# Two relational layers of a graph network: scaled rows stored one strip earlier, and statistics placed behind the next strip's bias addition

**Profile.** The page is one execution under the profiler, slowest core; times in us unless marked ns, Lnnn a source line. Parts: engine busy times, 40 slices in busy tenths (PEclk is TensorE's granted clock), DMA queues, the critical chain, the costliest instruction groups (busy, mean ns, idle before and its releaser), DMA issues. The chain is left out here.

```text
span 3444.9 us, 90805 instructions
## 1 busy us (share of the span) xinstructions
PE 2975.5 (86%) x27040; PEld 1853.9 (54%) x27068; DVE 2577.1 (75%) x7869; ACT 1780.2 (52%) x5112; POOL 2051.0 (60%) x2081
## 2 busy tenths in 40 slices
PE   5684849839999999997899999999799998898887
PEld 4573638825555555554455555555455555455554
DVE  4647979957777777875788888888755554788887
ACT  3240014414444444443677777777633333688777
POOL 0077720047666766663776667667377776666664
PEclk9999965569999999998999999999899999899999
DMA  0000030036666656665455555555466665677776
GB/s 16 1 3 2 2 103 2 3 86 177 171 169 169 172 167 167 174 175 138 122 149 148 144 146 147 144 146 145 111 163 177 176 177 155 183 203 203 196 201 170
DMA packets 342363, 456.79 MB, mean 133 GB/s; under 512 B 83868, under 2 KB 311893, under 8 KB 341717
## 3 DMA queue, kind: packets, MB, share of 16 engines
q1 hardware_dynamic: 276405, 333.18, 31.0%
q0 software_dynamic: 65824, 121.94, 16.8%
HBM read 317.78 MB, written 136.92 MB: 132 GB/s over the span
## 5 line engine op out<-in xcount | busy, mean ns | idle before, releaser
L2836 PE MATMUL r_ps_h<-r_sel,r_y 128*128 128x384 bf16 x2620 | 737.8, 332 | 36.5 <-DVE r_y L2617 32.0
L2726 ACT ACTIVATE r_y<-r_yt,n_rw 128x128 f32<-128x128 f32 (+1 forms) x1310 | 440.1, 392 | 527.6 <-DVE r_yt L2596 207.4
L2549 POOL DMA_INDIRECT r_xg<-in_x,n_idx x524 | 519.9, 992 | 240.1 <-issue 235.5
L2549 POOL DMA_INDIRECT r_xg<-dram_h,n_idx x524 | 506.7, 967 | 219.7 <-issue 212.1
L2836 PEld LDWEIGHTS r_ps_h<-r_sel,r_y 128*128 128x128 bf16 x2620 | 257.8, 98 | 379.4 <-DVE r_y L2617 187.7
L3006 POOL DMA_INDIRECT k_xg<-dram_hs,n_gi x328 | 316.2, 964 | 195.8 <-PE k_ps_h L3213 92.7
L2836 PE MATMUL r_ps_h<-r_sel,r_yr 128*128 128x384 bf16 x1310 | 432.1, 330 | 0.0
L3006 POOL DMA_INDIRECT k_xg<-dram_x,n_gi x328 | 320.8, 978 | 140.1 <-issue 94.9
L2609 DVE TENSOR_SCALAR r_sel<-n_iota,n_rw 128x384 bf16<-128x384 f16 x1310 | 387.8, 345 | 0.0
L1555 POOL DMA_INDIRECT dram_slots<-b_recs,b_rowi x196 | 215.0, 1097 | 225.5 <-DVEq L1679 163.4
L2615 DVE TENSOR_TENSOR r_yr<-r_y 128x384 f32<-128x384 f32 (+1 forms) x524 | 253.3, 483 | 98.2 <-ACT r_y L2726 78.6
(11 more groups left out here) (382 smaller groups left out, 6438.8 us busy)
## 6 DMA issues: line engine op xcount, KB each, us to landing
r_xin<-in_xt SPq DMA_DIRECT2D x131, 192.0 KB, 2.5
r_cb<-dram_crow SPq DMA_DIRECT2D x131, 192.0 KB
dram_h1t<-r_hc SPq DMA_DIRECT2D x131, 192.0 KB, 2.5
dram_h<-r_outb SPq DMA_DIRECT2D x131, 192.0 KB
r_xin<-dram_h1t SPq DMA_DIRECT2D x131, 192.0 KB, 2.5
dram_x<-r_outb SPq DMA_DIRECT2D x131, 192.0 KB
k_xin<-dram_x SPq DMA_DIRECT2D x131, 192.0 KB
dram_hs<-k_outb SPq DMA_DIRECT2D x131, 192.0 KB
```

What stands on the lines that cost most here:

```text
L2549: G.indirect_dma_start(to_, None, gathered[0:sh.N, :], bass.IndirectOffsetOnAxis(ap=at, axis=0)) \
L2726: ins = C.activation(y[0:n, q, c, :], yt[0:n, q % 2, c, :], ACT.Copy, scale=at_of(rw, j)[0:n, TILES + c:TILES + c + 1])
L2836: ins = M.matmul(acc, piece, sel[:, h, c, :], start=False, stop=c == last_tile and k == 2)
```

**Timings so far.**

- Time: 3441.41 us, median of 3 runs (3434.63 to 3442.63)
- The profiled execution: 3446.62 us, span 3444.9 us
- Busy share of the span: PE 86%, PEld 54%, DVE 75%, ACT 52%, POOL 60%
- Busy in 1050 to 1250 us (first layer): PE 188.59, DVE 152.88, ACT 94.66, POOL 135.90 us; PEclk 0.97, DMA share 0.61
- Busy in 1850 to 2100 us (second layer): PE 241.48, DVE 220.97, ACT 185.10, POOL 172.65 us; PEclk 1.00, DMA share 0.51

**Reference program.**

```python
for l in range(N_LAYERS):                      # 2
    W, b = (rgcn_weights[l], rgcn_biases[l])
    agg = segment_sum(output[srcs], seg, num_segments=2 * R * n).reshape(2 * R, n, -1)
    hidden = output @ W[-1] + b[-1]
    for r in range(R):                         # 9
        for inv in (0, 1):
            s = r + R * inv
            msum = agg[s] @ W[s] + count[s] * b[s]
            hidden = 2.0 * (hidden + msum) / cnt[s]
    if l + 1 < N_LAYERS:
        hidden = relu(hidden)
    output = hidden
x = layernorm(x + output)
```

**Modification.** In the first layer, SyncE's step j stores the scaled hidden rows of strip j-1, where it was strip j-2, and then loads the scales of strip j+3, where it was j+2, into the tile that strip j-1 has left. Both now come ahead of the store of the output rows of strip j-2, which stays. In the second layer, VectorE's three statistics instructions of strip j-1 go from behind the residual addition to behind the bias addition of strip j+1, directly ahead of the aggregation that reads them.

```diff
--- before.py
+++ after.py
@@ -2514,14 +2514,15 @@
                         load_ysp(j + QUAD, q)
                         load_c9(j + QUAD, q)
                         load_own(j + QUAD, q)
+                    if not last and (whole or j >= 1):
+                        k, qk = j - 1, (q - 1) % QUAD
+                        sp.wait_ge(hc_sb, j)
+                        sp.sem_inc(carried, 1)
+                        store_hc(k, qk)
+                        if whole or k + QUAD < NS:
+                            load_cb(k + QUAD, qk)
                     if whole or j >= 2:
                         k, qk = j - 2, (q - 2) % QUAD
-                        if not last:
-                            sp.wait_ge(hc_sb, j - 1)
-                            sp.sem_inc(carried, 1)
-                            store_hc(k, qk)
-                            if whole or k + QUAD < NS:
-                                load_cb(k + QUAD, qk)
                         sp.wait_ge(out_sb, j + 1)
                         sp.sem_inc(carried, 1)
                         move_rows(sp, sh, to, outb[:, qk, :], k, True, st_out[qk])
@@ -2529,11 +2530,11 @@
                             load_res(k + QUAD, qk)
 
                 each_strip_of(sp, sh, step)
+                if not last:
+                    sp.wait_ge(hc_sb, NS)
+                    sp.sem_inc(carried, 1)
+                    store_hc(NS - 1, (NS - 1) % QUAD)
                 for k in (NS - 2, NS - 1):
-                    if not last:
-                        sp.wait_ge(hc_sb, k + 1)
-                        sp.sem_inc(carried, 1)
-                        store_hc(k, k % QUAD)
                     sp.wait_ge(out_sb, k + 3)
                     sp.sem_inc(carried, 1)
                     move_rows(sp, sh, to, outb[:, k % QUAD, :], k, True, st_out[k % QUAD])
@@ -2634,13 +2635,13 @@
                     if not isinstance(j, int) or j >= 2:
                         v.wait_ge(out_sb, j + 1)
                     V.tensor_tensor(z[:, h, :], ps_o[:, 0:NSLOT], xres[:, q, :], ALU.add).then_inc(o_free, 1)
+
+                def variance(j, q):
+                    h = q % 2
                     v.wait_ge(o_free, j + 2)
                     for b in range(BL):
                         ins = V.bn_stats(stats[:, h, b, :], z[:, h, b * D:(b + 1) * D])
                     ins.then_inc(stat_sb, 1)
-
-                def variance(j, q):
-                    h = q % 2
                     v.wait_ge(stat_sb, j + 1)
                     v.sem_inc(passed, 1)
                     for b in range(BL):
```

**Outcome.** The edit saved 1.7% of the run time.

The changed kernel takes 3379.37 us, a median of 4 runs (3366.22 to 3384.75), against 3438.02 us for the kernel before (4 runs, 3434.52 to 3442.63). The ratio is 0.9828, with a 95% interval of 0.9803 to 0.9853: 59 us faster, near the forecast in all. The two layers share it quite otherwise than forecast.

The account below looks back on a forecast made before the run. With engines close together, the last wait in each of 131 strips was taken to set the change's worth. The layers' 37 + 26 = 63 us of 3441, shaded for other waits, gave 3385 us, range 3345 to 3422.

Parts of the forecast that it names:

- 37 us from the first layer: First layer, TensorE: gains 0.2 to 0.35 us in each strip, taken as 131 x 0.28 = 37 us.
- 26 us from the second: Second layer, earlier bias addition with the statistics moved behind it: 0.2 us a strip, 131 x 0.2 = 26 us.
- the wait for the broadcast scales would vanish: First layer, VectorE: scales issued 6.6 us sooner, so the wait, at most 3.2 us long (54.4 us in 67 strips), should vanish.
- the new semaphore wait costs nothing: First layer, SyncE: the new wait is free, as strip j-1's scaled row is made before strip j closes.
- The step that failed in the first layer: First layer, TensorE's product with the scaled own rows: waits of 23.4 and 37.1 us, priced at 0.28 us a strip.
- the bias addition would start about 0.37 us sooner: Second layer, VectorE: moved ahead of the 0.68 us statistics, the bias addition starts about 0.37 us sooner.
- the statistics would fill VectorE's 0.60 us of idle time: Second layer, VectorE: the moved statistics fill the 0.60 us idle before the remainder, but the aggregation's wait is no longer covered.
- 0.2 us a strip would be left over as a gain: Second layer: after VectorE's wait of some 0.2 us for the product, a gain of 0.2 us a strip, 26 us.
- The other side that was named: Both layers: crowded transfers leave the first without gain, the second loses at most 26 us: 3467 us; chance of slower 0.04.
- Its other half: Second layer, VectorE: an exposed 0.2 us a strip lengthens it by at most 131 x 0.2 = 26 us.

**Why the total came out as forecast, and neither of its two terms did.**

The forecast was 3385 us; 3379.37 us was measured, 59 us (1.7%) under the kernel before. It summed 37 us from the first layer and 26 us from the second and shaded the sum. Measured in the traces, the first layer gave 69.9 us and the second lost 3.5 us. The total was near by luck: one term was too small by 33 us, the other too large by 30 us.

**Main cause: the scales are loaded one strip earlier.** The prediction said that the wait for the broadcast scales would vanish, since they come a strip sooner and the longest wait was 3.2 us. That step was right. By the landing records of the first layer a load of the scales takes 3.7 us from the end of its issue to its landing in the median and 6.5 us at most before the change, and 3.9 and 6.5 us after it, so the transfer itself did not become faster. But before the change VectorE was ready for them 3.5 us after their issue in the median, and waited in 83 of 131 strips; after it, 9.1 us after, 8.3 us at the least, and it never waited. With SyncE's half of the change alone (store and load one strip earlier, the statistics in their old place) the kernel took 3378.37 us, ratio 0.9818; with nothing but the load moved, and the store of the scaled rows left in its old place, 3373.22 us, ratio 0.9794. Both have a first layer of 781.2 us, as with the whole change, where it had been 851.0 us. The earlier store is not needed for the gain. The prediction's remark that the new semaphore wait costs nothing also holds: SyncE's only wait from 850 to 1500 us is still the one for the closed strip.

**The step that failed in the first layer is its size.** The prediction took the price from TensorE's wait at its product with the scaled rows (23.4 us at the matmul, 37.1 us at the weight load, in 98 of 131 strips) and so came to 0.28 us a strip. The measured 69.9 us are 0.53 us a strip. The wait acts on another path, through VectorE's own order of work, which can be seen in one strip. The timeline of the kernel before:

```profile
1200.88 0.34 PE L2836 MATMUL r_ps_h<-r_sel,r_y 128*128 128x384 bf16 x1
...
1201.78 0.99 ACT L2726 ACTIVATE r_y<-r_yt,n_rw 128x128 f32<-128x128 f32 x3 [0.93 <-DVE r_yt L2595]
...
1205.05 0.56 DVE L2622 TENSOR_TENSOR r_xt<-r_xin,r_cb 128x384 f32<-128x384 f32 x1 [3.04 <-DMA r_cb<-dram_crow]
...
1205.53 0.55 DVE L2615 TENSOR_TENSOR r_yr<-r_y 128x384 f32<-128x384 f32 x1
...
1205.66 1.65 PE L2885 MATMUL r_ps_h<-r_xt,n_wself 128*128 128x384 f32 x2 [2.31 <-DVE r_xt L2622]
...
1206.72 0.10 PEld L2836 LDWEIGHTS r_ps_h<-r_sel,r_y 128*128 128x128 bf16 x1 [0.56 <-DVE r_y L2617]
...
1207.10 0.53 PE L2836 MATMUL r_ps_h<-r_sel,r_y 128*128 128x384 bf16 x1
```

VectorE takes its instructions in the program's order. While it stands before the scaled rows for 3.04 us, the remainder behind them (`r_yr`, the next step in splitting the rows into bf16 pieces) stands too, though ScalarE finished its input at 1202.77, and TensorE's scatter, which needs the remainder, comes later too. TensorE shows only a part of this as a wait at the product with the scaled rows; another part lies in its waits for the pieces, here over 850 to 1500 us (us in total, times, longest), before and after:

```profile
PEld r_ps_h L2836 <- DVE r_y L2617: 65.7, 98, 0.9
```

```profile
PEld r_ps_h L2837 <- DVE r_y L2618: 54.1, 107, 0.6
```

TensorE's clock adds to it. The scatter matmul took 0.34 us at 1200.88, ahead of the wait, and 0.53 us at 1207.10: after TensorE's pause the granted clock was at its lower level, 1.2 GHz, from 1205 to 1211 us. Over the first layer's 851.0 us the clock records show 30.7 us at that level before the change, and none after it; at half the rate that is worth 15 us at most.

The two shares can be told apart by cutting each strip at three of VectorE's instructions (sums over 130 strips, which together went from 857.4 to 787.0 us). From the bias addition to the remainder, where VectorE's wait for the scales lies, the sum fell from 292.2 to 234.7 us. From the last of the pieces to the next bias addition, a stretch of TensorE's work, it fell from 488.3 to 474.4 us. The short rest, remainder to last piece, stayed at 77 to 78 us. So some 57 us are the wait and some 14 us the clock. Three other kernels with the same late load bear this out: they spent 6.8, 6.8 and 23.9 us at the lower level, and their stretch of TensorE's work was 3.7, 3.9 and 10.2 us longer than in the changed kernel. The first of them, with only the statistics moved, had a first layer of 844.2 us, 63 us above the changed kernel's.

VectorE waited 69.5 us for the scales over the layer, and that this is nearly the measured gain of 69.9 us is a coincidence. With only the statistics moved it waited 71.4 us for a layer that was 63 us too long. The wait alone was worth some 57 us, since part of it had covered a wait for ScalarE, which now shows ahead of the remainder (850 to 1500 us, before and after):

```profile
DVE r_yr L2615 <- ACT r_y L2726: 2.5, 11, 0.4
```

```profile
DVE r_yr L2616 <- ACT r_y L2727: 20.0, 67, 0.4
```

**The second layer gained nothing, because VectorE's work behind the bias addition took over from ScalarE's.** The prediction said that the bias addition would start about 0.37 us sooner (right: the product's end to the addition fell from 0.39 to 0.05 us, means of 110 strips), that the statistics would fill VectorE's 0.60 us of idle time ahead of the remainder, and that 0.2 us a strip would be left over as a gain. This last step failed. Before the change the path from the addition to the remainder led through ScalarE, which scales the rows (the weighting), and took 1.785 us. With the statistics in that stretch VectorE's own chain is the longer one: addition, statistics 0.67 us, 0.15 us idle ahead of the aggregation that reads them, aggregation 0.31 us, and two selections 0.52 us (the matrices of zeros and ones by which the scatter puts rows in their place). Statistics and idle time put 0.82 us into 0.60 us; the stretch grew to 1.96 us where no selection was slow, and to 2.154 us in the mean. Gain and loss, 0.35 and 0.37 us a strip, cancel; the other two parts of the strip, remainder to scatter (1.21 and 1.20 us) and scatter to the next product's end (2.96 us in both), did not move. With only the statistics moved the kernel lost 0.28% (3448.39 us, ratio 1.0028, 1.0011 to 1.0045). The 3.5 us are the smallest estimate of the loss: two more kernels with the old order had a second layer of 815.8 and 817.3 us, where the kernel before had 821.6 us, and two with the new order both had 825.1 us. With the two selections put ahead of the bias addition, into the time in which VectorE waits for the product, the stretch behind the addition fell to 1.835 us, the second layer from 825.1 to 796.0 us, and the kernel to 3356.56 us. The time from the product to the addition then was 0.12 us. So the early addition can pay, but only with that work out of the way.

**Part of that loss is a collision with the gathers.** The prediction did not reckon with slower selections. Their mean in the second layer rose from 343 to 381 ns. Selections that start 0.5 to 0.6 us after a gather on GpSimd took 504 ns in the mean before the change and 514 ns after it, in nearly all other phases 287 to 351 ns. In the changed order more of them fall into this phase, above all the last one ahead of the remainder, which took over 460 ns in 102 of 120 strips, in the kernel before in 2. With the second layer's gathers left out from strip 4 on, none took over 322 ns, and the stretch behind the bias addition fell to 2.02 us. Yet without them the second layer was still no shorter in the new order than in the old (809.9 against 807.8 us, one run each), so the collision is a part of the loss and not the whole. The Trainium skill, page "SBUF — State Buffer", section "SBUF: two separate sides", says that VectorE and GpSimd share one pair of SBUF ports under an exclusive lock, which some VectorE instructions need. That agrees with a selection being held up by gathers; but here only one part of a gather's 0.94 us holds it up, and by about 0.2 us, not for the whole of the instruction. No run here shows that it is this lock.

**The other side that was named** was 3467 us, with scales that are late however early they are issued. It did not come: transfers grew no faster, but with 8.3 us at hand at the least their longest, 6.5 us, no longer matters, although the DMA share rose from 0.62 to 0.69. Its other half, a longer second layer through the wait for the statistics, came in part: 3.5 us by the traces, not 26 us.

**What to carry to other kernels.**

Price a wait on an engine that works in order by what it delays on the loop that sets the strip, not by the wait that one consumer shows. Here the 23 to 37 us that TensorE showed were too little, and VectorE's own 69.5 us were more than the 57 us that the wait was worth, since another wait stood behind it; the rest of the gain came from the clock. Set the distance of a prefetch by the longest landing time: 3.5 us were too near for landings of 3.7 us in the median and 6.5 us at most, 8.3 us were enough. When work is moved off one path, add up the engine's whole stretch in which it lands: an idle time of 0.60 us does not take in 0.67 us of statistics and the 0.15 us of idle time that they brought with them. The time in which an engine already waits, here VectorE ahead of the bias addition, is the place for work with no deadline.

**What was not expected of the hardware.**

A gather on GpSimd delays a selection on VectorE by about 0.2 us (some 500 instead of 300 ns), but only where the selection starts about 0.5 us into the gather. So the same code can run at another speed when its phase to the gathers shifts: with SyncE's half of the change alone, the second layer's code is that of the kernel before, but its selections took 332 instead of 343 ns in the mean, and the layer 815.8 us (1590.7 to 2406.5) instead of 821.6 us.
